# A planned transformer block on eight cores: the timetable is laid out anew, with the lock between VectorE and GpSimd in the plan

## The chip, the cores and the metric

The kernel runs on all 8 cores of one Trainium2 chip, each with 4 of the 32 images. The cores don't talk to each other. The metric is the device time of the slowest core, in microseconds (us), as the median over runs.

## The reference

Each image is 56 x 56 tokens of 64 channels. Three layers follow each other:

```python
# 1. windowed attention with shifted 7x7 windows, 8 heads of 8, then an MLP
win = windows(roll(ln1(x)));  q, k, v = win @ qkv_w.T + qkv_b      # 49 tokens per window
attn = softmax(q * s @ k.T + bias[rel_index] + mask) @ v
x = x + roll_back(attn @ proj_w.T + proj_b)
x = x + ln3(gelu(ln2(x) @ fc1_w.T + fc1_b)) @ fc2_w.T + fc2_b
# 2. linear attention over the whole image, 16 heads of 4
n = ln(x); q, k, v = split(n @ W_qkv.T);  k, v = ln(k), ln(v)       # unbiased std
kv = k.T @ v / 3136
x = x + gelu((q @ kv + n) @ W_proj.T + b_proj) + n
# 3. mixture of 8 experts, the best 2 of each token
n = ln(x); w = top2(softmax(n @ Wr + br))
x = x + sum_e w_e * (gelu(ln(n) @ W1[e] + b1[e]) @ W2[e] + b2[e])
```

Layer 2 needs the sum `kv` over all tokens of an image before any token of that image can go on.

## The kernel before

**Tiling.** A tile holds two windows, 98 tokens on the partitions. A group is four tiles (392 tokens). An image has 8 groups, a core has 4 images, so there are 32 groups. All work is done group by group, in about 180 small steps for each.

**Front and back.** The front of a group is layer 1 and the sums for layer 2: statistics and normalization (`st1`, `mv1`, `z`), q, k, v, the scores, a softmax, the projection (`x1`), a second norm (`z2`), the MLP, a third norm (`u`), and the part of `kv` (`kvn`, `Gs`). When an image's 8 fronts are done, four small steps on TensorE (`mixp0` to `mixp3`) and four on VectorE (`mixd0` to `mixd3`) make its mixing matrix. Then the image's backs can run: `lp`, `t2` (sum into `tu`), `stx`, `xn`, the router, the products of all experts (`in0` to `in15`, each a pair of float16 products, high and low part of the weights; `out0` to `out3`, eight float32 products each), `yg0` to `yg3`, the sums `ya0` to `ya2`, `comb`, `fin` (writes `yo`) and the store `sto`. So a core does the fronts of its first image alone, then fronts of an image mixed with backs of the one before, and at the end backs alone.

**Who does what.** VectorE normalizes: `z` at L1227, `z2` and `u` at L1215, `xn` at L1383, four instructions each, one for each tile. It expands keys for two tiles (`keA`, writes `kexp`, L1234), adds the bias to the scores out of PSUM (`sb0` to `sb3`, write `sc`, L1251), and sums at L1373 into `tu`. GpSimd (POOL) takes the reciprocal roots (`r2` adds an epsilon to the variance, `pw2` raises to the power -0.5, L1505 and L1511; `ru`, `pwu` and others likewise), subtracts the maxima of the softmax (`sub0` to `sub3`, L1539), expands keys for the other two tiles (L1531), builds the bias for the first image's groups (`bi`, L1490), and sums experts (L1601 to L1607). ScalarE does exp, GELU, square roots and copies, SyncE issues all loads and stores. The steps hand over through semaphores, one for each kind of product.

**The order.** Each engine runs its steps in one fixed order, written out when the program is made. It comes from `TIMETABLE`, a table in the source (L106 and on) with a due time for each step of each group in hundredths of a microsecond. Only the order of the entries within an engine counts on the chip; no engine waits for an hour. The same due times deal out the eight banks of PSUM: a step of TensorE that needs a bank takes the one whose last reader is due first, and waits for that reader's semaphore.

```python
ORDER = {eng: [(step, n) for _, step, n in sorted(
    (due(step, n), step, n) for step in (FRONT[eng] + " " + BACK[eng]).split() ...)]
...
b = min(holder, key=lambda b: holder[b][0])
bank_of[use, n], freed_by[use, n] = ps[b], holder[b][1]
holder[b] = (due(reader, n), (signal.split(":")[0], n, int(signal.split(":")[1])))
...
def program(eng, steps):
    for step, n in ORDER[eng]:
        steps[step](Group(n))
```

Of the kernel before, what the change touches and what calls it, by code (L numbers as in the profile page):

```python
# [42 lines left out]
def constants():  # L43
# [64 lines left out]
    hot: 2065  # L108
    csum: 3879
    eoff: 3996  # L110
    zT: 4770 5175 5705 6091 8831 9998 11648 13667 14824 17178 18152 19941 21561 23353 30014 32197 34306 37216 40568
        43117 45686 46749 49454 53503 56476 59379 61836 63428 67274 69642 74798 75673
    k: 4908 5313 5881 6852 8986 10474 11785 14102 15469 17503 18428 20599 21746 23531 30604 32923 35268 38108 40902
        43472 46535 48961 51208 54420 56646 60141 62468 65233 67751 71711 75211 77226
    q: 4941 5430 5999 7054 9020 10507 11819 14220 15541 17694 18779 20654 21779 25290 31435 34067 35735 38739 41408
        44356 48398 49421 52047 55147 57885 60800 63541 66302 69352 73307 76155 77260
    v: 4975 5346 5914 6918 9086 10540 11877 14135 15871 17557 18862 20841 21812 25323 31543 34599 36498 39531 42555
        45743 48451 49678 53113 55255 58005 60908 63574 66335 70189 73617 76188 77486
    s0: 5083 5523 6229 7465 9222 10881 12212 14732 16070 17828 19612 21469 23258 28871 31685 34326 35923 39357 42362
        45279 48609 49586 52316 55897 58590 61587 63844 66513 69920 73701 76374 78086  # L120
    s1: 5201 5788 7088 7946 10287 11128 13355 15002 16653 18335 19961 22700 24926 29730 32487 34852 36953 40588 42659
        46442 48995 50492 53523 56198 58944 62723 64987 66932 70314 73997 77007 78428
    pT0: 6562 7582 8654 10102 11220 13447 15686 17022 18501 20200 22268 24401 29064 32217 34100 36202 40382 42780
        43873 48776 50941 52928 56290 58271 61856 63659 66684 70407 74233 76702 78601 80477
    pT1: 6609 7657 8712 10147 11350 13574 15731 17066 18581 20247 22365 24704 29155 32343 34145 36246 40427 42827
        44007 48821 50986 52973 56335 58318 61901 63704 66728 70452 74278 76754 78646 80686
    pT2: 6691 7711 8788 10190 11394 13624 15774 17110 18631 20325 22408 24748 29198 32390 34188 36290 40471 42870
        44054 48864 51029 53016 56379 58361 61944 63747 66788 70495 74322 76797 78690 80730
    pT3: 6736 7785 8851 10233 11962 13723 15817 17198 18725 20388 22507 24873 29280 32433 34252 36333 40514 42914
        44266 48907 51154 53059 56422 59194 61988 63790 67097 70538 74365 76840 78973 80773  # L130
    o0: 6790 7839 8916 10379 12015 13799 15956 17251 18947 20453 22581 25176 29389 32792 34758 36583 40680 43023 44976
        49087 51953 53277 56495 59248 62041 64267 67373 70648 74499 76894 79078 80827
    o1: 6813 7861 8939 10402 12038 13821 15978 17274 18969 20476 22604 25199 29411 32814 34781 36605 40702 43045 44998
        49110 51976 53300 56518 59270 62064 64395 67396 70670 74521 76917 79257 80849
    o2: 6832 7881 8959 10422 12058 13841 15998 17294 18989 20547 22623 25218 29431 32834 34800 36625 40722 43065 45018
        49129 51995 53320 56538 59290 62121 64442 67416 70690 74541 76936 79277 80869
    o3: 6885 7913 9053 10441 12180 14069 16017 17471 19008 20566 22667 25238 29450 32854 34820 36644 40742 43085 45037
        49149 52015 53339 56557 59347 62140 64462 67435 70709 74560 76975 79297 80928
    oT: 7002 8038 9170 10625 12304 14253 16162 17641 19283 20688 22820 26816 29678 32994 34945 36841 40850 43235 45227
        49280 52245 53451 56903 59526 62416 64935 67625 70859 74708 77100 79535 81136  # L140
    onT: 7180 8297 9421 10834 13040 14519 16560 17933 19536 20926 23015 27402 29976 33232 35698 37236 41179 43434
        45706 49548 52497 53694 57182 59799 62685 65195 67916 71134 74982 77449 79882 81445
    proj: 7302 8420 9597 10973 13275 14653 16746 18073 19704 21048 23139 27758 30637 33434 35843 37864 41329 43620
        45940 49764 52646 53843 57402 60042 62866 65761 68038 71336 75131 77737 80234 81595
    z2T: 8091 9314 11265 12833 14312 16050 17536 19041 20632 22560 24362 28447 31665 34232 36894 39071 42341 44429
        47268 50585 53427 54798 58569 60780 63936 66605 68878 72296 76134 78554 80998 82753
# [1699 lines left out]
```

How the kernel before makes its waits and increments, by code:

```python
        def now(eng, name, g, d=0, t=None):  # L668
            if g.n + d >= 0:
                eng.wait_ge(S[name], count(name, g, d, t))
# [30 lines left out]
        def take(eng, use, g):  # L702
            if freed_by[use, g.n]:
                name, n, t = freed_by[use, g.n]
                if name == "mix":
                    eng.wait_ge(mix_dve, 4 * (n // GROUPS) + t + 1)
                else:
                    now(eng, name, Group(n), 0, t)
# [19 lines left out]
        @block.sync  # L729
        def _(sp):
            sp.dma_start(cs[:, :], cst).then_inc(weights_in, 16)
            sp.dma_start(packed[:, :], wts).then_inc(weights_in, 16)
            sp.dma_start(relb, rel.partition_broadcast(128)).then_inc(rel_in, 16)
            sp.dma_start(xg[:, 0:1, :], x[0:1, :, 0:GT, :].rearrange("o p t c -> p o (t c)")).then_inc(x_in, 16)
            for half in range(2):
                sp.dma_start(w1raw[C * half:C * (half + 1), :], w1).then_inc(experts_in, 16)
            sp.wait_ge(cleared, 1)
            for w in range(2):
                sp.dma_start(mask_sb[w * C:w * C + WA, 0:TILES * WA].rearrange("q (p k) -> q p k", k=WA),
                             amask.rearrange("(p w) q k -> w q p k", w=2)[w]).then_inc(mask_in, 16)
# [3 lines left out]
            def load_x(g):  # L745
                if g.n == 0:
                    return
                sp.wait_ge(x_in, 16 * g.n)
                now(sp, "x1_ready", g, -XBUF)
                j = g.j % GROUPS
                sp.dma_start(xg[:, g.j % XBUF:g.j % XBUF + 1, :],
```

## Time and profile before

| | before |
|---|---|
| median of 3 runs | 1089.04 us (1087.43 to 1092.77) |
| the profiled execution | 1090.63 us |
| its span (slowest core, core 3) | 1088.9 us |
| spans of the 8 cores | 1075.0 to 1088.9 us |
| granted TensorE clock, mean of a core | 0.926 to 0.944 |
| instructions | 29979 |

The span is from the first to the last instruction on one core. The profiler takes one execution. TensorE's weight loads (PEld) overlap its products (PE), and the busy time of an engine counts overlapping instructions once. A wait inside an instruction counts as its duration.

### The profile page before, as it was taken

The page shows a single profiled execution, that of the slowest core. Times are in us where ns is not written, and L with a number is a line of the kernel's source. Part 1 is how long each engine was busy: PE and PEld are TensorE (multiplying, and loading weights), DVE is VectorE, ACT ScalarE, POOL GpSimd, SP SyncE. Part 2 cuts the span into 40 slices and gives each one's busy share as a digit, 9 for nine tenths or more (in the row PEclk, how much of TensorE's full clock was granted, in tenths as well). Part 3 has the DMA queues.
Part 4 walks back from the last instruction along what each step waited for, and adds up shares of the span by engine and source line. Part 5 has one row for each costly group of instructions (what it writes and reads, how often), then busy time and mean ns, then how long its engine had stood idle before and what let it go on. Part 6 is the DMA issues. An engine that isn't in the chain of part 4 may idle for free. (4 is left out here: it accounts for less than half of the span.)

```text
span 1088.9 us, 29979 instructions; the slowest of 8 cores (1075.0 to 1088.9 us)
## 1 busy us (share of the span) xinstructions
PE 915.1 (84%) x9876; PEld 604.0 (55%) x9876; DVE 859.1 (79%) x3375; ACT 758.7 (70%) x1449; POOL 658.2 (60%) x1134
## 2 busy tenths in 40 slices
PE   4657787787888997999879899888998989889997
PEld 2545676565645564666556565555655655444443
DVE  4589899998977789788887999889886987574443
ACT  0335577685686896877778788878787977656664
POOL 2777866665765667566755666567566654375432
PEclk9687888898789999899989999999999999999999
DMA  7000000000022101201111001111111012112322
GB/s 170 16 2 9 6 10 5 9 6 9 2 54 55 36 14 36 64 14 35 39 39 39 24 28 33 40 39 38 37 39 36 12 40 56 34 40 69 75 70 59
DMA packets 31076, 39.10 MB, mean 36 GB/s; under 512 B 7364, under 2 KB 30404, under 8 KB 30660
## 3 DMA queue, kind: packets, MB, share of 16 engines
q1 hardware_dynamic: 30924, 37.19, 13.6%
q8 instruction: 81, 1.33, 0.5%
q14 instruction: 71, 0.58, 0.2%
HBM read 33.49 MB, written 3.69 MB: 34 GB/s over the span
## 5 line engine op out<-in xcount | busy, mean ns | idle before, releaser
L1753 ACT ACTIVATE ht<-ps,packed 128x392 f32<-128x392 f32 x512 | 270.0, 590 | 44.4 <-PE ps L1066 32.7
L1076 PE MATMUL ps<-ht,we 128*64 128x392 f32 x1024 | 194.0, 505 | 7.6 <-ACT ht L1753 5.5
L1066 PE MATMUL ps<-xs,we_hi 128*128 128x392 f16 x512 | 174.1, 340 | 8.5 <-DVE yg L1439 4.4
L1066 PE MATMUL ps<-xs,we_lo 128*128 128x392 f16 x512 | 172.5, 337 | 0.0
L1539 POOL TENSOR_TENSOR sc<-sc,mx 113x392 f32<-113x392 f32 x128 | 107.7, 855 | 48.6 <-DVE mx L1256 48.1
L1076 PEld LDWEIGHTS ps<-ht,we 128*64 128x64 f32 x1024 | 65.5, 136 | 85.5 <-issue 64.2
L1439 DVE SCALAR_TENSOR_TENSOR yg<-ps,packed,gb 128x392 f32<-128x392 f32 x128 | 76.9, 612 | 42.6 <-DMA gb<-gates 31.9
L1511 POOL TENSOR_TENSOR rs<-ve,cs 98x4 f32<-98x4 f32 x96 | 99.7, 1039 | 11.2 <-DVE z L1227 1.7
L1066 PEld LDWEIGHTS ps<-xs,we_hi 128*128 128x128 f16 x512 | 51.7, 101 | 67.4 <-issue 19.9
L915 PE MATMUL ps<-cs,pr 113*98 113x113 f32 x512 | 72.6, 291 | 14.4 <-ACT pr L1669 8.2
L1505 POOL TENSOR_TENSOR ve<-mv,cs 98x4 f32<-98x4 f32 x96 | 21.8, 227 | 99.8 <-DVE mv L1209 99.7
L1628 ACT ACTIVATE pt<-ps 98x392 f32<-98x392 f32 x128 | 58.8, 500 | 30.4 <-PE ps L915 29.7
L1251 DVE TENSOR_TENSOR sc<-ps,bias 113x392 f32<-113x392 f32 x128 | 67.8, 551 | 14.4 <-PE ps L904 8.4
L904 PE MATMUL ps<-kexp,qs 32*64 32x196 f32 x1024 | 62.0, 359 | 15.7 <-DVE kexp L1234 8.1
L915 PEld LDWEIGHTS ps<-cs,pr 113*98 113x98 f32 x512 | 57.4, 143 | 24.7 <-issue 11.0
L1256 DVE TENSOR_REDUCE mx<-sc 113x8 f32<-113x392 f32 x128 | 66.8, 545 | 0.0
L1227 DVE TENSOR_SCALAR z<-xg,less,rs 98x64 f32<-98x64 f32 x128 | 53.6, 479 | 13.3 <-POOL zhl L1526 7.9
L1066 PEld LDWEIGHTS ps<-xs,we_lo 128*128 128x128 f16 x512 | 51.3, 100 | 21.5 <-issue 1.9
L1601 POOL TENSOR_TENSOR yg<-yg 128x392 f32<-128x392 f32 x32 | 32.9, 1029 | 49.5 <-DVE yg L1439 49.5
L984 PE MATMUL ps<-packed,hnt 128*98 128x64 f32 x512 | 51.3, 255 | 0.2
L984 PEld LDWEIGHTS ps<-packed,hnt 128*98 128x98 f32 x512 | 48.5, 170 | 5.3 <-issue 3.7
L904 PEld LDWEIGHTS ps<-kexp,qs 32*64 32x64 f32 x1024 | 35.7, 140 | 26.5 <-issue 17.7
(211 smaller groups left out, 2341.5 us busy)
## 6 DMA issues: line engine op xcount, KB each, us to landing
gb<-gates SPq DMA_DIRECT2D x128, 196.0 KB, 4.2
xg<-in_x SPq DMA_DIRECT2D x32, 98.0 KB
out_y<-yo SPq DMA_DIRECT2D x32, 98.0 KB
bias<-in_rel SPq DMA_DIRECT2D x1, 1200.5 KB, 12.8
bias<-in_w SPq DMA_DIRECT2D x2, 512.0 KB
packed<-in_wts SPq DMA_DIRECT2D x1, 871.5 KB, 7.9
gb<-in_amask SPq DMA_DIRECT2D x2, 300.1 KB
we<-in_w SPq DMA_DIRECT2D x1, 512.0 KB
```

The costliest lines, as they stand in the source:

```text
L904: last = pe.matmul(bank(f"s{pair}{half}", g)[C * w:C * (w + 1), 4 * WA * t2:4 * WA * (t2 + 1)], qs[chans, WA * t:WA * t + C], kexp[chans, ...
L915: last = pe.transpose(bank(f"pT{t}", g)[0:TOK, 128 * hp:128 * hp + ROWS], pr[0:ROWS, 2 * pair + half, 4 * WA * t2 + TOK * hp2:4 * WA * t2 ...
L984: last = pe.matmul(bank("fc2", g)[0:TOK, C * t:C * (t + 1)], hnt[:, t, h, :], wf2[:, h, :], start=(h == 0), stop=(h == 1))
L1066: last = pe.matmul(bank(f"in{b}", g)[:, 0:GTOK], we1[half][:, 128 * b:128 * (b + 1)], xs[:, g.j % 2, :], start=(half == 0), stop=(half == 1))
L1076: last = pe.matmul(bank(f"out{p}", g)[C * e:C * (e + 1), 0:GTOK], we2[:, b, :], ht[:, b % 8, :], start=(h == 0), stop=(h == 1), skip_group ...
L1251: dve.tensor_tensor(sc[0:ROWS, i, :], bank(f"s{i // 2}{i % 2}", g)[0:ROWS, 0:HEADS * WA], bias[0:ROWS, 4 * (g.j % GROUPS) + i, :], ALU.add ...
L1256: dve.tensor_reduce(mx[0:ROWS, i, :], sc[0:ROWS, i, :].rearrange("p (h k) -> p h k", k=WA), AX, ALU.max)\
L1439: dve.scalar_tensor_tensor(out=yg[:, p, :], in0=bank(f"out{p}", g)[:, 0:GTOK], scalar=be2[:, p:p + 1], in1=gb[:, p, :], op0=ALU.add, op1=A ...
L1511: pool.tensor_tensor(rs[L][:, g.j % 2, :], ve[L][:, g.j % 2, :], k("minushalf")[0:TOK], ALU.pow)\
L1539: pool.tensor_tensor(s, s, mx[0:ROWS, i, :].unsqueeze(2).to_broadcast([ROWS, HEADS, WA]), ALU.subtract)\
L1628: act.activation(dst, src, ACT.Copy, scale=scale).then_inc(S[signal], 1)
L1753: act.activation(ht[:, b % 8, :], bank(f"in{b}", g)[:, 0:GTOK], ACT.Gelu, bias=be1[:, b:b + 1], scale=1.0 / WSCALE).then_inc(S["h_ready"], 1)
```

## The change

Every entry of `TIMETABLE` gets a new due time. The new times come from a planner that knows that certain instructions of VectorE and the instructions of GpSimd can't run at once; they also rest on other prices for TensorE's steps. The lists of steps, the steps' code and the rule for banks stay as they are. What differs in the program is the order of the steps within each engine, and the banks. The diff has 749 lines; this is its core, with the entries that are spoken of below.

```diff
@@ -105,376 +105,376 @@
 TIMETABLE = """
...
-    in0: 25408 27062 28797 31032 35016 37626 39766 43137 46020 48702 51879 54724 57810 60377 63467 66420 68898 71637
...
-    in1: 25445 27120 28834 31069 35053 37663 39803 43198 46057 48739 51916 54761 57848 60414 63504 66457 68935 71674
...
-    z: 3315 4190 5145 5701 8280 9544 11378 13388 14493 16839 17788 19276 21239 23040 24000 28774 31688 34527 36967
...
-    u: 11241 12155 13477 14766 16003 18313 20122 20923 22751 25686 27391 30162 33293 36678 38270 41246 45131 45980
...
-    mixd0: 22714 43217 64375 86092
...
-    t2: 24176 24386 24514 24627 24740 35122 35338 38412 43877 45551 47888 51003 53833 57145 59958 63073 65288 67367
...
-    fin: 27846 29946 32148 34703 38735 41063 43420 47393 49345 53334 55711 59015 61500 64081 67430 70928 72899 74545
-        76731 81123 83836 85366 86705 88686 90240 91196 93001 94187 95559 97229 98360 99613
...
-    pw2: 7664 8807 10900 12168 13812 15360 17185 18522 20172 21976 23535 28080 31136 33749 36340 38676 41650 43927
...
+    in0: 27254 28892 30653 32468 35959 38657 40716 43940 47129 49760 52946 55668 58704 61442 64351 67438 69692 72116
...
+    in1: 27313 28925 30708 32502 35992 38690 40749 43974 47162 49793 52979 55702 58737 61475 64384 67471 69725 72149
...
+    z: 2353 3864 4243 4532 9495 10109 12260 13713 15476 17611 18696 20655 22214 24643 25051 30454 33817 36551 38394
...
+    u: 11632 12918 14280 15930 17293 19423 21271 22658 24128 27206 28502 32220 35202 37988 39886 42264 46293 47177
...
+    mixd0: 24733 44194 65848 86369
...
+    t2: 26007 26114 26255 26382 26673 28620 29969 31916 44852 46874 48503 51331 54542 58489 60665 64511 66581 68864
...
+    fin: 30017 31753 33300 36308 39810 42158 44273 48390 50602 54167 57089 60532 62960 65688 68261 70837 74446 74924
+        76918 81954 84096 85946 86401 89201 90806 91739 93185 93919 95159 96399 97621 98610
...
+    pw2: 8287 9397 11716 12820 14364 16185 17843 19506 21093 23012 24433 29299 32447 35616 37303 40191 42789 45199
...
```

## Rows read from the trace of the kernel before

**Rows 1.** The page's first part: busy us of each engine (share of span).

```profile
PE 915.1 (84%) x9876; PEld 604.0 (55%) x9876; DVE 859.1 (79%) x3375; ACT 758.7 (70%) x1449; POOL 658.2 (60%) x1134
```

**Rows 2.** Stages of the span: length, busy us of each engine, TensorE's granted clock, DMA.

```profile
core 3: us, PE busy (x) PEld busy (x) DVE busy (x) ACT busy (x) POOL busy (x), PEclk, DMA share, GB/s
100.00:330.00 230.00, 185.29 (x2354) 142.89 (x2352) 209.55 (x828) 162.23 (x294) 155.72 (x260) 0.85 0.05 14
330.00:780.00 450.00, 398.75 (x4583) 265.98 (x4580) 383.66 (x1550) 353.36 (x675) 287.17 (x500) 0.97 0.14 36
780.00:950.00 170.00, 152.34 (x1574) 93.92 (x1571) 133.68 (x524) 134.00 (x257) 93.43 (x164) 0.99 0.13 35
950.00:1089.00 139.00, 120.19 (x804) 60.79 (x802) 65.77 (x297) 83.19 (x180) 62.25 (x127) 0.97 0.24 61
```

**Rows 3.** By line, t1s and yo: durations min/median/max ns, first and last start.

```profile
L1354 DVE COPY t1s<-ps x4: 195/208/222, 260.9 to 946.0; 65x64 f32<-65x64 f32 x4
L1446 DVE TENSOR_TENSOR yo<-ps,tu x32: 356/414/426, 319.4 to 1086.1; 98x256 f32<-98x256 f32 x32
```

**Rows 4.** Groups of VectorE instructions: busy us, mean ns of one | idle before.

```profile
L1251 DVE TENSOR_TENSOR sc<-ps,bias 113x392 f32<-113x392 f32 x128 | 67.8, 551 | 14.4 <-PE ps L904 8.4 <-ACT pr L1669 5.7
...
L1227 DVE TENSOR_SCALAR z<-xg,less,rs 98x64 f32<-98x64 f32 x128 | 53.6, 479 | 13.3 <-POOL zhl L1526 7.9 <-POOL less L1520 5.2
L1215 DVE TENSOR_SCALAR z<-x,mv,rs 98x64 f32<-98x64 f32 x128 | 46.5, 424 | 4.1 <-POOL rs L1511 3.7
...
L1215 DVE TENSOR_SCALAR u<-tt,mvu,rsu 98x64 f32<-98x64 f32 x128 | 43.0, 397 | 4.2 <-POOL rsu L1511 3.9
L1383 DVE TENSOR_SCALAR xn<-tu,mvx,v 98x64 f32<-98x64 f32 x128 | 40.1, 375 | 3.3 <-POOL v L1580 3.3
...
L1234 DVE TENSOR_TENSOR kexp<-kt,cs 128x392 f32<-128x392 f32 x32 | 32.0, 1001 | 3.8 <-ACT kt L1628 3.8
...
L1373 DVE TENSOR_TENSOR tu<-gp,tu 98x256 f32<-98x256 f32 x32 | 18.0, 561 | 5.1 <-ACT gp L1723 4.9
```

**Rows 5.** The same lines one by one: durations min/median/max ns, first and last start.

```profile
L1251 DVE TENSOR_TENSOR sc<-ps,bias x128: 500/552/567, 52.9 to 864.2; 113x392 f32<-113x392 f32 x128
L1227 DVE TENSOR_SCALAR z<-xg,less,rs x128: 210/303/4430, 33.2 to 801.1; 98x64 f32<-98x64 f32 x128
L1215 DVE TENSOR_SCALAR z<-x,mv,rs x128: 272/307/2356, 83.8 to 904.2; 98x64 f32<-98x64 f32 x128
L1215 DVE TENSOR_SCALAR u<-tt,mvu,rsu x128: 281/307/2018, 129.1 to 930.1; 98x64 f32<-98x64 f32 x128
L1383 DVE TENSOR_SCALAR xn<-tu,mvx,v x128: 282/306/1843, 287.0 to 1041.0; 98x64 f32<-98x64 f32 x128
L1234 DVE TENSOR_TENSOR kexp<-kt,cs x32: 527/567/8855, 42.7 to 852.7; 128x392 f32<-128x392 f32 x32
L1373 DVE TENSOR_TENSOR tu<-gp,tu x32: 353/415/2366, 277.7 to 996.4; 98x256 f32<-98x256 f32 x32
```

**Rows 6.** Timeline at 61 us (start, length); last line, who waited for kexp.

```profile
61.04 8.86 DVE L1234 TENSOR_TENSOR kexp<-kt,cs 128x392 f32<-128x392 f32 x1 [0.83 <-ACT kt L1628]
61.42 3.65 POOL L1490 TENSOR_TENSOR bias<-ht,gb 113x392 f32<-113x392 f32 x4
...
65.03 0.84 POOL L1531 TENSOR_TENSOR kexp<-kt,cs 128x392 f32<-128x392 f32 x1
...
65.83 3.64 POOL L1490 TENSOR_TENSOR bias<-ht,gb 113x392 f32<-113x392 f32 x4
...
  PE ps L904: 8.1, 1
```

**Rows 7.** Timeline of TensorE in the tail: start, length.

```profile
1002.08 0.33 PE L1066 MATMUL ps<-xs,we_hi 128*128 128x392 f16 x1
1002.25 0.33 PE L1066 MATMUL ps<-xs,we_lo 128*128 128x392 f16 x1
```

**Rows 8.** Groups of TensorE and ScalarE instructions: busy us, mean ns | idle before, releasers.

```profile
L1066 PE MATMUL ps<-xs,we_hi 128*128 128x392 f16 x512 | 174.1, 340 | 8.5 <-DVE yg L1439 4.4 <-ACT ht L1753 1.2 <-DVE x L1277 1.0
...
L1718 ACT ACT_TABLE_LOAD x31 | 39.8, 1283 | 0.7 <-DVE kvss L1325 0.2
```

More of the change, by code:

```diff
@@ L107 @@
 TIMETABLE = """
[L108 to L146, printed above, removed]
@@ new lines @@
+    mixp0: 24642 44130 65761 86325
+    mixp1: 24820 44299 65898 86405
+    mixp2: 24966 44410 65977 86579
+    mixp3: 25060 44519 66116 86679
+    lp: 25228 25365 25581 25718 25852 26661 26697 26732 44724 45814 48246 51153 54354 57782 60358 63453 66372 67754
+        70232 74900 75976 76601 79265 83972 86894 86930 86998 87067 87103 87516 87552 87588
+    xnT: 27132 28709 29758 31881 35354 37968 39786 43453 46939 49110 51268 54975 57493 60927 63254 66693 69095 71417
+        74267 77060 78658 80030 82824 85708 88039 88708 90470 90781 91294 92584 94124 95808
@@ new lines @@
+    mv1: 2105 2707 3236 3836 8147 8990 11403 12886 14548 16662 18029 19704 20951 22983 24558 27467 32454 35704 37454
+        39763 43039 45414 47769 51303 54471 55878 59110 61486 64693 67396 69379 72909
+    z: 2353 3864 4243 4532 9495 10109 12260 13713 15476 17611 18696 20655 22214 24643 25051 30454 33817 36551 38394
+        40540 43401 46072 48959 51975 55051 56717 59848 62597 65759 68774 71333 73985
+    pos1: 2955
+    wcen: 3316
+    eb: 3954
+    keA: 4332 5014 5560 7430 10554 11510 13111 15319 17212 18484 20535 22090 23736 26937 32337 34230 36651 39985 42427
+        44790 47984 50555 52445 56325 58385 61438 63906 66665 69452 72650 76041 77561
@@ new lines @@
+    mvu: 10498 11591 13802 15566 16335 19147 20796 22414 23330 25754 27893 31866 34921 37572 39546 41764 45680 46907
+        49379 53161 56252 57841 61358 63535 66712 69833 72402 74866 78602 80873 83017 84742
+    u: 11632 12918 14280 15930 17293 19423 21271 22658 24128 27206 28502 32220 35202 37988 39886 42264 46293 47177
+        50466 53352 57000 58027 61707 63817 66899 70534 72750 75107 78943 81258 83222 84943
+    ul: 12535 13416 14980 16744 17468 20100 21917 22851 24600 27695 28742 32829 35445 38361 40095 42537 46487 47844
+        50665 53711 57174 58191 61871 64060 67080 71159 72955 75347 79621 81439 83433 85122
@@ new lines @@
+    zl: 2938 4165 4454 5135 9743 10978 12643 14091 15739 17780 18957 20817 22418 24969 25735 30746 34623 36726 39027
+        42201 44647 47080 49276 52382 55461 58426 60694 63202 66014 69263 71536 75978
+    w1lo: 3467
+    keB: 4374 5055 5933 8207 10683 11552 13152 14661 16283 18606 19940 21837 23920 25927 32140 34507 36471 39433 42347
+        44710 48297 50385 52486 55762 58111 61791 64431 66501 68605 73213 76082 77712
+    bi: 4652 5198 6014 6375 7069 7471 8734 10193
+    sub0: 5601 6736 7901 9145 10898 12151 13975 16363 17941 19673 21191 23277 25487 31225 33190 35720 37908 41434
+        43811 46613 50036 51895 53738 57317 59968 62876 65409 67869 70454 73805 76801 78863
```

654 lines of the change are left out of this document (332 added, 322 removed).

## Prediction

> **What bounds the kernel now.** I read the page's busy times first: TensorE (PE) 84% of the span, VectorE (DVE) 79%, ScalarE 70%, GpSimd (POOL) 60% [rows 1]. No engine is full over the whole, so an average names no bound. The stages say more [rows 2]. From 100 to 330 us VectorE is busy 209.55 of 230 us, while TensorE has 185.29 at a granted clock of 0.85. From 330 on TensorE leads, with 398.75 of 450 and 152.34 of 170 (clock 0.97 and 0.99), and VectorE follows with 383.66 and 133.68. From 950 to the end, with expert work alone, TensorE has 120.19 of 139 and VectorE half of it. So VectorE bounds the front, both the middle, TensorE the tail.
>
> Next I set the chip against the timetable in the code, whose entries are hundredths of a microsecond (the last `fin` is 99613, thus 996.1 us). The copy into `t1s` is step mixd0, the write of `yo` is step fin [rows 3]. The timetable has the first mixd0 at 227.1, and it starts at 260.9: 33.8 us late. The first fin: 319.4 against 278.5, 40.9 late. The last mixd0: 946.0 against 860.9, 85.1 late. The last fin: 1086.1 against 996.1, 90.0 late. So the chip loses 41 us in the first 319 us, 44 in the middle and 5 in the tail.
>
> What makes it late? Compare the mean of a VectorE instruction [rows 4] with its median [rows 5]; one shape should take one time. z of the first norm has mean 479 and median 303 ns, 128 times: 22.5 us beyond the usual. z of the second norm, 424 against 307: 15.0. u, 397 against 307: 11.5. xn, 375 against 306: 8.8. kexp, 1001 against 567, 32 times: 13.9. The sum into tu, 561 against 415: 4.7. Together 76 us. All of them read SBUF alone. The sum `sc`, with an input in PSUM, has no such excess: no duration of 128 is above 567, the mean is 551 [rows 4, 5]. What holds the others is to be seen at 61 us [rows 6]: kexp starts at 61.04 and lasts 8.86 us, just as long as GpSimd runs nine instructions one behind another (61.42 to 69.47), and it ends when GpSimd pauses. So a VectorE instruction of this kind doesn't run beside GpSimd's; it waits, and the wait stands in its own duration. Everything queued behind it on VectorE waits too, and TensorE's score products waited 8.1 us for this kexp [rows 6].
>
> Beside it stands a rule: the Trainium skill, SBUF, "Who interferes with whom", says that a VectorE instruction with two SBUF inputs, or in a two-port mode, shares a port pair with GpSimd, and that whoever issues first has it for one whole instruction. The trace agrees on who is hit, and not on the length, which was nine instructions. By the rule kexp's 8.86 us would have been under 1, the 76 us would be 68, and the no-change rival below would come out 8 us lower.
>
> **The change part by part.** Nothing is computed otherwise; both timetables have the same 5,681 entries. What changes is the order within each engine, and the PSUM banks, which are dealt out from the same entries.
>
> The plan. A step's planned price is the smallest distance from one of its entries to its engine's next entry; summed over all executions VectorE goes from 717 to 719 us and GpSimd from 672 to 656, about the same. TensorE falls from 902 to 792: an expert's pair of products (in0 to in1 in the diff) is 0.37 us before and mostly 0.33 after. The trace settles which is true: products follow each other every 0.17 us (1002.08, 1002.25), 0.33 a pair, where the clock is full [rows 7]. The old plan had 12% of room on TensorE, the new one has none.
>
> Then I laid each VectorE step over the GpSimd steps of its plan. Before, z stands under GpSimd work for 78% of its time, z2 75, u 65, xn 85, keA 95, t2 67. After, it is 6, 5, 5, 5, 11 and 11. The new plan puts them where GpSimd is still, and its end already holds that cost: last fin 986.1 against 996.1, with the first mixd0 at 247.3, the first fin at 300.2 and the last mixd0 at 863.7.
>
> The sum is made against the profiled execution, 1090.6 us with a span of 1088.9. Its last fin starts at 1086.1 [rows 3], so 4.5 us lie behind that. New plan: 986.1 + 4.5 = 990.6, plus what the chip will be late.
>
> Late by the lock. The plan is packed: of 289 longer steps of this kind, 209 have a GpSimd entry right at their end. One stands in the diff: u of the third group at 142.80, and GpSimd's pw2 of the fifth group at 143.64, though its r2 (142.46, 0.34 long) is done at 142.80. On the chip nothing keeps pw2 back; if it is first, u waits, and behind it on VectorE all the rest. A mean GpSimd instruction is 658.2 us / 1134 = 0.58 us [rows 1], so all 209 lost would be 121 us. The bounds are nothing and the 76 us of today, the nearest measurement. I take a third of the 121, 40 us, since many of the ties are held by data too: GpSimd's ru must wait for mvu, which the new order puts behind z.
>
> Late by the clock. Some 580 of TensorE's 792 us lie behind 330 us; at the 0.97 granted there [rows 2] they take 18 us more. VectorE shares that bound, so I take half, 9 us, with 0 and 18 as the bounds. In the front the clock was 0.85, but VectorE's 91% covers it; without that cover the some 200 us of products there would take 35 us more, and this is the slower rival's cause.
>
> Banks: one is reused in the order of due times by the same rule. The experts' products waited 4.4 us for yg and 1.2 for ht in all [rows 8]; I cost the new deal at nothing, with 5 us either way.
>
> Tables: ScalarE reloads one whenever its function changes kind, 1283 ns each. By the order the old timetable has 96 loads and the new one 96 (31 ahead of the square root, as in the trace [rows 8]; then 29). Nothing. SyncE's queue: 50 of 161 entries move, four places at most, and GpSimd issues no DMA. I cost that at nothing; the 5 us of the banks stand for it too.
>
> Sum: 990.6 + 40 + 9 = 1039.6. The profiled run stands 1.6 above the median of 1089.0, so 1038, said as 1040.
>
> **The rivals.**
> First: the plan holds to the letter, 990.6 - 1.6 = 989 us. For it: the old plan's lateness of 90 is little more than the 76 of the lock. Against it: the ties and the clock. 8%.
>
> Second: the lock goes on costing what it costs, at other places. 986.1 + 76 + 18 + 4.5 - 1.6 = 1083, the sum's upper bounds; with the 5 us for banks or the queue it is 1088, no change. For it: GpSimd has as much to do, and the order binds each engine to itself, never VectorE to GpSimd. Against it: in the front, where most is lost, six in ten of these steps would have to meet GpSimd that the plan keeps clear. 9%.
>
> A rule speaks for this second one: the Trainium skill, SBUF, "Who interferes with whom", says that issue order decides who blocks. Taken strictly, a plan that fixes each engine's own order can't choose the winner.
>
> Third, slower: the first image comes late and nothing wins it back. The new order has the first mixd0 20.2 us later (247.3 for 227.1), for the sake of a faster middle and tail. If TensorE's clock of 0.85 in the front, with no room left in its prices, makes this stage late by the same 33.8 us, it comes at 281.1; if the rest then takes what it took (1086.1 - 260.9 = 825.2), the last fin is at 1106.3 and the time 1109. Against it: VectorE, not TensorE, set the front. It decides when the last fin is over 105 us late on its plan. 13%.
>
> **How the numbers follow.** The forecast has 70%, with a range of its own of 1008 to 1075 (19 to 86 us late). Faster by over 0.5% is 70 + 8 = 78%; within 0.5%, about what a measurement of this kernel can tell from nothing, 9%; slower 13%. The range of 8 in 10 takes in the second rival and leaves out most of the first and all of the third: 1005 to 1094.
>
> **What would show it.** Right: the first mixd0 near 265, the first fin near 315, the last fin near 1036; a mean of z (first norm) under 400 ns; no kexp of 8.9 us; VectorE's instructions and GpSimd's taking turns. Wrong: z, u and xn with today's means (second rival); the first mixd0 after 275 (third); or short means and yet a late end, with TensorE idle in the middle for ScalarE or for a bank, which would make the plan's order, not the lock, the cause.

## The result and the profile after

The changed kernel takes 1098.13 us (median of 20 executions, 1088.71 to 1155.34), the kernel before in the same rounds 1088.72 us (median of 20, 1085.89 to 1101.13). The ratio of the changed kernel to the one before is 1.0058, with a 95% interval of 1.0033 to 1.0084: it is slower by 0.6%. 1040 us and a range of 1005 to 1094 were forecast. Now and then an execution falls into a slower state, in which the cores of one die take some per cent longer (4 of the changed kernel's 20 did something of the kind); ratios leave such executions out and are made from means, so that 1.0058 is not the quotient of the two medians.

The profiled execution takes 1095.59 us, with a span of 1093.8 us on the slowest core, core 1. The eight spans go from 1079.9 to 1093.8 (before: 1075.0 to 1088.9). The mean granted clock of a core is 0.913 to 0.926 (before: 0.926 to 0.944). Where this text gives a time at the lower of the two levels (1.2 GHz, half of 2.4), it is worked out from this mean: (1 - clock) x 2 x span. On core 1 that is 0.085 x 2 x 1093.8 = 186 us.

First the page's busy time of each engine, then the stages by the same cuts as in [rows 1, 2]:

```profile
PE 933.5 (85%) x9876; PEld 608.1 (56%) x9876; DVE 850.2 (78%) x3375; ACT 762.2 (70%) x1449; POOL 650.9 (60%) x1134
```

```profile
100.00:330.00 230.00, 184.69 (x2364) 147.50 (x2364) 197.79 (x799) 153.29 (x278) 141.57 (x237) 0.81 0.02 6
330.00:780.00 450.00, 403.64 (x4412) 259.50 (x4413) 379.63 (x1510) 351.98 (x666) 279.80 (x497) 0.95 0.13 36
780.00:950.00 170.00, 159.45 (x1686) 99.58 (x1685) 139.30 (x572) 141.06 (x273) 103.47 (x186) 0.99 0.16 44
950.00:1094.00 144.00, 130.32 (x871) 63.89 (x869) 72.80 (x328) 91.81 (x194) 64.63 (x131) 0.97 0.22 60
```

The whole of the packed plan brought VectorE from 859.1 to 850.2 us of busy time. TensorE runs the same instructions and is busy for 18 us more, at a clock of 0.81 from 100 to 330 us and 0.95 from 330 to 780, where [rows 2] have 0.85 and 0.97. Between 100 and 330 us VectorE gets through 799 instructions where it got through 828.

Next the copy into `t1s` (mixd0) and the write of `yo` (fin), which stand in [rows 3] for before:

```profile
L1354 DVE COPY t1s<-ps x4: 209/214/221, 283.5 to 958.9; 65x64 f32<-65x64 f32 x4
L1446 DVE TENSOR_TENSOR yo<-ps,tu x32: 355/416/425, 342.5 to 1091.1; 98x256 f32<-98x256 f32 x32
```

Against the plans, on the slowest core of each:

| us | first mixd0, late | to the last mixd0, late | to the last fin, late | late in all |
|---|---|---|---|---|
| before | 260.9 (plan 227.1), 33.8 | 685.1 (633.8), 51.3 | 140.1 (135.2), 4.9 | 90.0 |
| after | 283.5 (247.3), 36.2 | 675.4 (616.4), 59.0 | 132.2 (122.4), 9.8 | 105.0 |

The new plan asks for a front 20.2 us longer and gives 30.2 back behind it. The chip pays the whole price, 22.6 us, and gives back 17.6. That is +5.0 us at the last fin, in one execution of each.

Now the groups of VectorE, to be read beside [rows 4], and the durations of two of them beside [rows 5]:

```profile
L1227 DVE TENSOR_SCALAR z<-xg,less,rs 98x64 f32<-98x64 f32 x128 | 44.2, 406 | 9.8 <-POOL zhl L1526 6.8 <-POOL less L1520 3.1
L1383 DVE TENSOR_SCALAR xn<-tu,mvx,v 98x64 f32<-98x64 f32 x128 | 43.2, 400 | 3.9 <-POOL v L1580 3.9
L1215 DVE TENSOR_SCALAR z<-x,mv,rs 98x64 f32<-98x64 f32 x128 | 41.7, 387 | 2.9 <-POOL rs L1511 2.7
L1215 DVE TENSOR_SCALAR u<-tt,mvu,rsu 98x64 f32<-98x64 f32 x128 | 37.3, 353 | 6.7 <-POOL rsu L1511 6.4 <-issue 0.2
L1234 DVE TENSOR_TENSOR kexp<-kt,cs 128x392 f32<-128x392 f32 x32 | 32.6, 1020 | 9.4 <-ACT kt L1628 9.4
L1373 DVE TENSOR_TENSOR tu<-gp,tu 98x256 f32<-98x256 f32 x32 | 16.4, 512 | 4.5 <-ACT gp L1723 4.4
```

```profile
L1227 DVE TENSOR_SCALAR z<-xg,less,rs x128: 215/303/3632, 23.0 to 828.3; 98x64 f32<-98x64 f32 x128
L1234 DVE TENSOR_TENSOR kexp<-kt,cs x32: 497/555/11004, 46.8 to 865.8; 128x392 f32<-128x392 f32 x32
```

The medians are those of before; the means are still far above them. Mean less median, times the count: z 13.2 us, z of the second norm 10.6, u 6.3, xn 11.9, kexp 14.9, tu 3.1, in all 60 us. Before it was 76. This sum is called the lock's excess from here on. It fell by 16 us in all, but rose by 1 for kexp and by 3 for xn. The longest kexp, 11.0 us, stands here in the timeline of the same place as [rows 6]:

```profile
61.26 3.25 POOL L1539 TENSOR_TENSOR sc<-sc,mx 113x392 f32<-113x392 f32 x4
...
61.94 11.00 DVE L1234 TENSOR_TENSOR kexp<-kt,cs 128x392 f32<-128x392 f32 x1 [1.82 <-ACT kt L1628]
...
64.46 0.85 POOL L1531 TENSOR_TENSOR kexp<-kt,cs 128x392 f32<-128x392 f32 x1
...
65.26 7.26 POOL L1490 TENSOR_TENSOR bias<-ht,gb 113x392 f32<-113x392 f32 x8
72.86 1.02 DVE L1251 TENSOR_TENSOR sc<-ps,bias 113x392 f32<-113x392 f32 x2
```

GpSimd runs thirteen instructions on end, and kexp ends just behind the last of them, at 72.9 us. The timetable has this kexp (keA of the third group) at 55.60 us and the first of the four subtractions (sub0 of the first group) at 56.01, right behind it; the two groups' biases follow at 60.14 and 63.75, without a pause in the plan either. On the chip the subtractions began at 61.26, while ScalarE's kt still kept VectorE waiting (1.82 us, the bracket), and kexp, at 61.94, came behind them. So what was lost was the place ahead of one step, and the price was the whole run.

### The profile page after: what moved, and what is told of

It is laid out like the page before. It is cut to its first block, busy times and chain, and to the rows that moved or that the text cites. A ratio compares the mean times of both kernels' runs of the same rounds, so it can differ in the third digit from the quotient of the medians.

```text
span 1093.8 us, 29979 instructions; the slowest of 8 cores (1079.9 to 1093.8 us)
## 1 busy us (share of the span) xinstructions
PE 933.5 (85%) x9876; PEld 608.1 (56%) x9876; DVE 850.2 (78%) x3375; ACT 762.2 (70%) x1449; POOL 650.9 (60%) x1134
## 4 chain that ended last, share of the span: by engine, by line
PE 48%; DVE 18%; ACT 8%; issue 7%; DMA 7%; SPq 1%; POOL 1%; DVEq 0%; POOLq 0%; ACTq 0%
PE ps L1076 12%; PE ps L1066 10%; DMA gb<-gates 4%; PE ps L915 3%; PE ps L984 2%; PE ps L904 2%; PE ps L964 2%; DVE sc L1251 2%; PE ps L1084 2%; DMA gates<-gtt 2%; PE ps L949 2%; PE ps L927 2%; PE ps L845 1%; DVE mx L1256 1%; DVE yg L1439 1%
## 5 line engine op out<-in xcount | busy, mean ns | idle before, releaser
L1076 PE MATMUL ps<-ht,we 128*64 128x392 f32 x1024 | 197.2, 507 | 1.5 <-ACT xs L1628 0.7
L1066 PE MATMUL ps<-xs,we_hi 128*128 128x392 f16 x512 | 173.7, 339 | 20.4 <-DVE yg L1439 5.5
L1539 POOL TENSOR_TENSOR sc<-sc,mx 113x392 f32<-113x392 f32 x128 | 106.8, 847 | 33.8 <-DVE mx L1256 33.5
L904 PE MATMUL ps<-kexp,qs 32*64 32x196 f32 x1024 | 65.2, 377 | 6.8 <-DVE kexp L1234 5.5
L984 PE MATMUL ps<-packed,hnt 128*98 128x64 f32 x512 | 55.3, 266 | 3.1 <-ACT hnt L1628 3.1
L984 PEld LDWEIGHTS ps<-packed,hnt 128*98 128x98 f32 x512 | 52.6, 182 | 8.7 <-issue 6.5
L1299 DVE BATCH_NORM_STATS2 st<-hid 98x6 f32<-98x256 f32 x128 | 46.4, 410 | 9.3 <-ACT hid L1697 8.9
L1227 DVE TENSOR_SCALAR z<-xg,less,rs 98x64 f32<-98x64 f32 x128 | 44.2, 406 | 9.8 <-POOL zhl L1526 6.8
## 6 DMA issues: line engine op xcount, KB each, us to landing
bias<-in_rel SPq DMA_DIRECT2D x1, 1200.5 KB, 12.1
```

What stands on the lines that cost most here:

```text
L904: last = pe.matmul(bank(f"s{pair}{half}", g)[C * w:C * (w + 1), 4 * WA * t2:4 * WA * (t2 + 1)], qs[chans, WA * t:WA * t + C], kexp[chans, ...
L984: last = pe.matmul(bank("fc2", g)[0:TOK, C * t:C * (t + 1)], hnt[:, t, h, :], wf2[:, h, :], start=(h == 0), stop=(h == 1))
L1066: last = pe.matmul(bank(f"in{b}", g)[:, 0:GTOK], we1[half][:, 128 * b:128 * (b + 1)], xs[:, g.j % 2, :], start=(half == 0), stop=(half == 1))
L1076: last = pe.matmul(bank(f"out{p}", g)[C * e:C * (e + 1), 0:GTOK], we2[:, b, :], ht[:, b % 8, :], start=(h == 0), stop=(h == 1), skip_group ...
L1539: pool.tensor_tensor(s, s, mx[0:ROWS, i, :].unsqueeze(2).to_broadcast([ROWS, HEADS, WA]), ALU.subtract)\
```

## The experiments

In every table below "mixd0" and "last fin" are the start of the first `t1s` and of the last `yo`, as the median over the eight cores of the profiled execution. By it, before has 259.9 and 1081.1, after 281.4 and 1083.4. The time of the kernel is that of the slowest core: the median core is only 2.3 us later in these two executions, and the rest is a wider spread. A ratio is always to the kernel before, run in the same rounds. Over the executions of the kernel before in the rounds of the experiments, the span of the median core lies between 1077.8 and 1083.9 us, with its middle at 1080.7; the execution of before that is shown here has 1083.8. So a difference of 3 us between two of these medians says nothing by itself, and a gain against before may look up to 3 us too large.

### Binding GpSimd to VectorE in the new order

The theory: the plan keeps VectorE's exclusive steps clear of GpSimd, and nothing on the chip does. So each step of GpSimd first waits for the steps of VectorE that the timetable has before it. In after_held a step of VectorE counts as before it if it also ends before it in the plan:

```diff
+ALONE = dict(z=("z_ready", 89), z2=("z2_ready", 89), u=("u_ready", 89), xn=("xn_ready", 89), keA=("kexp_dve", 47),
+             z2l=("z2lo_ready", 33), ul=("ulo_ready", 33), xl=("xlo_ready", 33), t2=("t2_ready", 33))
+held = dict.fromkeys(ALONE, -1)
+POOL = []
+
+def hold(eng, step, n):
+    for alone, (signal, cost) in ALONE.items():
+        m = max((m for m in GROUPS_ALL if due(alone, m) + cost <= due(step, n)), default=-1)
+        if m > held[alone]:
+            held[alone] = m
+            now(eng, signal, Group(m))
...
 def program(eng, steps):
     for step, n in ORDER[eng]:
+        if eng == "pool":
+            hold(POOL[0], step, n)
         steps[step](Group(n))
...
+POOL.append(pool)
```

`ALONE` names the steps of VectorE that can't run beside GpSimd, with the signal that each gives when it is done and its length in the plan; `now` waits for that signal.

> The new order, and GpSimd is made to keep to it: before a step of GpSimd it waits for every VectorE step of the kind that can't run beside it (z, z2, u, xn, keA, z2l, ul, xl, t2) that the timetable ends before it. Theory one (the lock is lost again on the chip because nothing binds GpSimd to VectorE): the mean of z of the first norm falls from 406 to under 330 ns, the lateness of the last fin on its plan falls from 105 to about 55 us, time about 1050, 4% under before. Theory two (the order was laid out for a TensorE at full clock, and the chip's is slower and runs at half clock in the first 300 us longer than before): z gets short, but the time stays within 1% of the new kernel's 1098, or is above it. A time above 1115 would say that the extra waits cost more than the lock.

Measured: 1084.63 us against 1086.34, ratio 0.9969 (0.9952 to 0.9986). The excess is 40 us; mixd0 277.6, last fin 1075.1. The sign is that of theory one, the size is not: 0.3% and not 4%, a mean z of 352 ns and not under 330, and the last fin of the slowest core 100.7 us late and not 55. The means say in part why:

```profile
L1241 DVE TENSOR_SCALAR z<-xg,less,rs 98x64 f32<-98x64 f32 x128 | 37.2, 352 | 10.5 <-POOL zhl L1541 7.3 <-POOL less L1535 3.2
...
L1248 DVE TENSOR_TENSOR kexp<-kt,cs 128x392 f32<-128x392 f32 x32 | 29.0, 907 | 11.9 <-ACT kt L1643 11.9
```

kexp's excess is 11 us still. Wherever the plan itself lets the two overlap a little, this condition binds nothing; the kexp of the timeline above is such a one (55.60 + 0.47 ends behind 56.01). after_bound therefore drops the end and binds by the starts:

```diff
-        m = max((m for m in GROUPS_ALL if due(alone, m) + cost <= due(step, n)), default=-1)
+        m = max((m for m in GROUPS_ALL if due(alone, m) < due(step, n)), default=-1)
```

> The new order with GpSimd bound more tightly than in the held kernel: a step of GpSimd waits for every one of the nine kinds of VectorE step that stands anywhere before it in the timetable, those that overlap it there too (the keA step at 55.6 us under the bias sums is one; in the held kernel one kexp still took 8.4 us). Lock theory: no kexp over 2 us, the lock's excess on VectorE falls from 64 to under 45 us, the first mixd0 from 277 to about 270, the time from 1085 to about 1075. If the time does not move although the excess falls, what is left of the lateness is not the lock's.

Measured: 1081.45 us against 1087.91, ratio 0.9864 (0.9828 to 0.9900). This ratio rests on two executions, so the kernel was run again:

> The kernel of after_bound once more, in five rounds, since its first interval rested on few executions. If what it gained is the binding of GpSimd's steps to VectorE's, the ratio to the kernel before comes out between 0.980 and 0.993 again, last fin of the median core near 1064 and the products of VectorE (z, u, xn) near 325 to 335 ns. If the first result was a lucky chip, the ratio is that of after_held, 0.995 to 1.000. The second theory, that the gain is the front's alone (first mixd0 at 267 where the changed kernel has 281), expects last fin later than 1070 with mixd0 at 267.

Measured: 1077.49 us against 1086.42, ratio 0.9899 (0.9871 to 0.9926). Mixd0 267.3, last fin 1061.3 (267.2 and 1063.8 the first time). Of the lock theory's marks only "no kexp over 2 us" fails: the longest took 4.1 us, and 5.5 the first time. The profile of this run (its lines stand 14 further down, up to the steps of ScalarE):

```profile
PE 941.5 (88%) x9876; PEld 613.5 (57%) x9876; DVE 802.4 (75%) x3375; ACT 762.6 (71%) x1449; POOL 643.3 (60%) x1134
```

```profile
L1229 DVE TENSOR_SCALAR u<-tt,mvu,rsu 98x64 f32<-98x64 f32 x128 | 34.5, 331 | 8.3 <-POOL rsu L1526 8.3
L1229 DVE TENSOR_SCALAR z<-x,mv,rs 98x64 f32<-98x64 f32 x128 | 34.0, 328 | 6.3 <-POOL rs L1526 6.3
L1397 DVE TENSOR_SCALAR xn<-tu,mvx,v 98x64 f32<-98x64 f32 x128 | 33.4, 324 | 6.7 <-POOL v L1595 6.6
L1241 DVE TENSOR_SCALAR z<-xg,less,rs 98x64 f32<-98x64 f32 x128 | 33.3, 323 | 11.6 <-POOL zhl L1541 7.6 <-POOL less L1535 4.0
...
L1248 DVE TENSOR_TENSOR kexp<-kt,cs 128x392 f32<-128x392 f32 x32 | 23.5, 733 | 11.6 <-ACT kt L1643 11.6
```

```profile
L1368 DVE COPY t1s<-ps x4: 208/212/221, 264.6 to 937.2; 65x64 f32<-65x64 f32 x4
L1460 DVE TENSOR_TENSOR yo<-ps,tu x32: 361/418/425, 324.1 to 1068.8; 98x256 f32<-98x256 f32 x32
```

VectorE is 48 us less busy than in the changed kernel. Of its idle time some moved up in the last columns: u now waits 8.3 us for `rsu` (6.4 unbound), so GpSimd's roots come later, by far less than the stalls were long. The excess is 17 us. The lateness of the last fin on its plan is 82.7 us (1068.8 against 986.1), 22.3 less than the 105.0 unbound, for 43 us less of excess. So the binding is worth 1.6 to 2.0% under the new order (1.0058 against 0.9864 and 0.9899), and this is the fastest version of all that ran complete.

What the front won, in the groups cut to the time ahead of the first mixd0. First after (0 to 283 us), then after_bound_again (0 to 265):

```profile
L1227 DVE TENSOR_SCALAR z<-xg,less,rs 98x64 f32<-98x64 f32 x54 | 21.6, 460 | 9.4 <-POOL zhl L1526 6.8 <-POOL less L1520 2.7
L1234 DVE TENSOR_TENSOR kexp<-kt,cs 128x392 f32<-128x392 f32 x13 | 20.7, 1593 | 6.8 <-ACT kt L1628 6.8
```

```profile
L1241 DVE TENSOR_SCALAR z<-xg,less,rs 98x64 f32<-98x64 f32 x56 | 13.5, 303 | 10.6 <-POOL zhl L1541 7.6 <-POOL less L1535 3.1
L1248 DVE TENSOR_TENSOR kexp<-kt,cs 128x392 f32<-128x392 f32 x13 | 11.1, 852 | 8.8 <-ACT kt L1643 8.8
```

z is at its usual time there, kexp at little over half of its mean unbound. On these two cores the excess of all six kinds ahead of mixd0 fell from 25 to 5 us, and mixd0 came 18.9 us earlier (283.5, 264.6). Behind it the excess fell from 33 to 12 us up to the last mixd0, and that stretch became 2.8 us shorter (675.4, 672.6). But these are the slowest core of each execution, not the same core, and the second is the one with the longest such stretch of its eight. The medians over the cores, in a table below, have 14.1 us in the front and 7.9 in the middle.

### The same binding in the old order

before_bound has the same lines as after_bound in the kernel before, by the old due times.

> The kernel before with the same binding by its own timetable, whose plan lets GpSimd run under these steps for 65 to 95% of their time. Theory one in its strict form (a bound GpSimd helps only with an order laid out for it): slower than 1086, by 1% or more, since GpSimd now waits where the plan had no such wait. If it is faster by as much as the new order is, the layout adds nothing and the binding is all.

Measured: 1085.08 us against 1087.91, ratio 0.9979 (0.9962 to 0.9995). It was expected to be slower by 1% or more, and isn't. Mixd0 is 253.8, last fin 1076.6.

```profile
L1241 DVE TENSOR_SCALAR z<-xg,less,rs 98x64 f32<-98x64 f32 x128 | 40.6, 378 | 21.0 <-POOL less L1535 12.0 <-POOL zhl L1541 8.7 <-issue 0.3
```

The excess went from 76 to 28 us, more than anywhere else, and bought 0.2%. z now sits idle for 21.0 us ahead of it (13.3 in [rows 4]), 12.0 of them for GpSimd's `less` (5.2). The old order puts GpSimd's work over VectorE's; if it is made to wait, the wait moves.

Now excess and lateness can be set side by side, stage by stage, as medians over the eight cores:

| us | excess ahead of the first mixd0 | first mixd0 | excess from there to the last mixd0 | that stretch |
|---|---|---|---|---|
| before | 35 | 259.9 | 40 | 684.6 |
| before_bound | 11 | 253.8 | 16 | 686.7 |
| after | 26 | 281.4 | 32 | 669.6 |
| after_bound_again | 5 | 267.3 | 12 | 661.7 |

In the old order 24 us less of excess in the front brought mixd0 6 us forward, and 24 less in the middle brought nothing. In the new order 20 less in the front brought 14 us, and 20 less in the middle brought 8. So a stall is never lateness one for one here, and what it is worth depends on the order it stands in. Order and binding are worth something only together: the new order alone is 0.6% slower, the binding alone 0.2% faster, both 1.0 to 1.4% faster.

### Is it TensorE, or its clock?

The change raised the time at the lower clock from 148 us to 178 on the median core. Two runs take work off TensorE, and then four give it more. Less work: the low half of the experts' first products is left out, in the kernel before and in the changed one. The output lacks those products.

```diff
-                for half in range(2):
+                for half in range(1):
...
-                                     start=(half == 0), stop=(half == 1))
+                                     start=True, stop=True)
```

> The kernel before, with the low half of the experts' first weights left out (512 products of 0.165 us, so TensorE has 85 us less to do); the result is rounded more coarsely for it. It is the yardstick for the next run. Both theories: faster; where TensorE bounds (tail, part of the middle) about half of 85 us is seen, so about 1045 to 1060.

> The new order with the same products left out. Theory two (TensorE is what the new order is late on): it gains more from it than the kernel before does, by 15 us or more, so it ends at or under the kernel before with light products. Theory one (lock): it gains what the kernel before gains, within 5 us, and stays 5 to 10 us behind it.

Measured: 1.0006 (0.9984 to 1.0029) and 1.0055 (1.0023 to 1.0087). 512 products of 0.17 us are gone and neither kernel is faster; both theories had expected the first at 1045 to 1060. The time at the lower clock rose from 148 to 193 us and from 178 to 235 (the last as the median over the executions behind the ratio). By the same executions the median core's span is 1081 us in both. Before has 1081 without the cut and the changed kernel 1086, so there the median core won 5 us, and the slowest core, which is the time, nothing.

More work: products whose result is thrown away are added among TensorE's steps, to fill its idle time in the front. after_awake has four behind the waits of five steps, after_idle_filled and before_idle_filled two ahead of the waits of ten:

```diff
-AWAKE, AWAKE_PRODUCTS = range(2, 11), 0
+AWAKE, AWAKE_PRODUCTS = range(2, 14), 2
...
+                stay_awake("zT", g)
                 now(pe, "zT_ready", g)
```

> The new order with 4 more products of 256 columns, thrown away, ahead of each of q, v, proj, fc10 and kv in the groups 2 to 12, so that TensorE idles less in the first 300 us, where the granted clock was 0.79 and 0.81. Theory two: the granted clock there rises to 0.9 or more, and the first mixd0 comes at least 8 us earlier than 281; time down by 5 to 10 us from 1098. Theory one: the clock rises, and mixd0 does not come earlier than 279, or later for the 20 products a group (about 2 us of TensorE's time each group).

> The new order, with 2 products of 256 columns, thrown away, ahead of the waits (not behind them, as in the run before) of ten steps of TensorE (zT, q, v, onT, proj, z2T, fc10, uT, kv, G) in the groups 2 to 13, so that they run in time in which TensorE would wait. Theory two (TensorE is on the path that sets the new kernel's end, and pays there for stretches at half clock): half-clock time of a core falls from 178 us to under 140, the first mixd0 from 281 to under 276, the time from 1098 to about 1090. Theory one (only the lock counts): no gain, or 2 to 10 us lost.

> The same filling in the kernel before. There TensorE is less on the path (VectorE is), so both theories: half-clock time falls from 147 us, and the time moves by less than 4 us from 1086, or gets longer. The gain of the new order over this one in the same filling is what tells the theories apart.

> The same binding, and the filling of TensorE's idle time in the groups 2 to 13. Filling alone brought the first mixd0 from 281.4 to 272.8 (median core). If clock and lock are two separate costs of the front, they add: the first mixd0 comes near 262, and the last fin of the median core some 6 us earlier than in the run before. If they are one cost, no more than 2 us.

| | ratio (95%) | mixd0 | last fin | lower clock |
|---|---|---|---|---|
| after_awake | 1.0119 (1.0088 to 1.0151) | 282.4 | 1089.7 | 139 |
| after_idle_filled | 1.0070 (1.0034 to 1.0106) | 272.8 | 1081.9 | 128 |
| before_idle_filled | 1.0011 (1.0000 to 1.0022) | 260.1 | 1080.8 | 113 |
| after_bound_idle_filled | 1083.41 us (5 executions; before 1087.91) | 264.4 | 1062.2 | 121 |

Ahead of the waits, the fillers take 50 us off the time at the lower clock in the new order (the clock from 100 to 330 us is 0.91 for 0.81), and the first mixd0 is 8.6 us earlier, as theory two had it; by the last fin 1.5 us are left, and the time, for which it had 1090, is 0.7% above before. In the old order they take 35 us off (0.94 for 0.85) and move nothing. With the binding the gain in the front is 3 us, so the two costs of the front don't add. The clock holds a part of the front of the new order, no more than some 9 us of what 50 us less can show; no run here became faster by it. That it has no part in the rest isn't shown, since 113 to 139 us at the lower clock remain in every one of these. Behind the waits the fillers cost 6 us, and mixd0 isn't earlier.

### A plan of one's own

A list scheduler of mine laid the same steps out twice, with the lock in the plan, once with TensorE's products at the full clock (plan to 950 us), once at a slower one (plan to 994). Here the first, with its own times for every step:

```diff
-    mixd0: 24733 44194 65848 86369
+    mixd0: 24545 42464 62593 82480
```

> A timetable laid out again by a simple list scheduler of my own: each engine takes the earliest step that can start, in the new timetable's priority; VectorE's exclusive steps and GpSimd's never overlap in it; TensorE's steps at full clock. It ends at 950 us on its own plan. Theory two: it is as late as the new order or more, 1090 to 1130, since it is packed tighter. Theory one: 1050 or less.

> The same scheduler and lock, with TensorE's steps priced 12% higher, as in the timetable before. It ends at 994 us on its own plan. Theory two (the price of TensorE is what the new order had wrong): faster than the run with full-clock prices by 10 us or more. Theory one: within 5 us of it or slower.

Measured: 1190.58 us, ratio 1.0951 (1.0930 to 1.0971), and 1192.63, 1.0944 (1.0904 to 1.0984). They were expected at 1090 to 1130 or under 1050, and fail as a test of the price of TensorE's products: my scheduler left out ScalarE's table loads, and these kernels have 114 and 117 of them (1283 ns each) where the others have 96. Those 18 and 21 more are 23 and 27 us of ScalarE; what the rest of the some 94 us is, the runs don't show. What they do show is that the time at which a plan ends says little: one of 950 and one of 994 us end on the chip at the same 1177 (last fin), 227 and 183 late.

### What holds the rest

after_bound_again is still 82.7 us late, with 17 of excess, so 65 us at the least are something else. To find their holder, the bound kernel was made lighter in one engine at a time, then in two and in three. bound_light_tensor leaves out the low products as above. bound_light_scalar has a plain copy for the exponential, the root and the tanh, so that 94 of ScalarE's table loads are gone; its output lacks the three functions. bound_light_vector takes the maxima of the scores over every second key.

```diff
-                act.activation(kvsd[:, :], kvss[:, :], ACT.Sqrt, scale=1.0 / (LD - 1)).then_inc(S["kv_sd"], 1)
+                act.activation(kvsd[:, :], kvss[:, :], ACT.Copy, scale=1.0 / (LD - 1)).then_inc(S["kv_sd"], 1)
...
-                dve.tensor_reduce(mx[0:ROWS, i, :], sc[0:ROWS, i, :].rearrange("p (h k) -> p h k", k=WA), AX, ALU.max)\
+                dve.tensor_reduce(mx[0:ROWS, i, :], sc[0:ROWS, i, :].rearrange("p (h k) -> p h k", k=WA)[:, :, ::2], AX, ALU.max)\
```

> after_bound with the low half of the experts' first products left out: 512 products of 0.17 us, some 85 us of TensorE's work less. after_bound stands at 0.986 and 0.990 of before. If what is still late there is TensorE's, the ratio falls to between 0.95 and 0.97; if it is as in after_light_products (the clock gives back what the work saves), it stays within 0.984 to 0.994.

> after_bound with the exponential, the square root and the tanh replaced by a plain copy of the same size, so that ScalarE keeps the one table of its GELU: some 90 table loads of 1.28 us, 117 us of its work, are gone. If what is still late is ScalarE's (the plan's steps wait behind table loads), the ratio falls to between 0.95 and 0.97. If ScalarE stands beside the path, it stays within 0.984 to 0.994. The theory that TensorE's time at half clock sets the pace expects no more than 0.98.

> after_bound with the maxima of the scores taken over every second key: 128 instructions of 544 ns come down to about 280, 34 us of VectorE's work less, none of it of the kind that waits for GpSimd. If VectorE still sets the pace of the front and the middle, the ratio falls by up to 0.03, to between 0.955 and 0.975; if TensorE and the hand-overs do, it stays within 0.984 to 0.994.

> after_bound with both: the low half of the experts' first products left out (85 us of TensorE) and ScalarE kept to one table (117 us of ScalarE). Alone they gave 0.9816 and 0.9766 where after_bound has 0.986 and 0.990, thus some 7 and 12 us. If each engine covers the other, both together give far more than the sum: a ratio under 0.955. If the reliefs add, 0.965 to 0.972. If the order's hand-overs hold the rest, it is no better than the better one, 0.972 to 0.978.

> bound_light_two with the maxima over every second key as well (34 us of VectorE by the count of instructions). Alone the lighter VectorE gave nothing, 0.9848. If it was covered by the other two, it now shows with 10 to 30 us, a ratio of 0.94 to 0.96; if VectorE isn't on the path under this order, the ratio is that of bound_light_two within 0.004.

| | busy less (profile) | ratio (95%) | last fin |
|---|---|---|---|
| after_bound, twice | | 0.9864, 0.9899 | 1061.3 |
| bound_light_tensor | PE 49 us | 0.9816 (0.9780 to 0.9852) | 1053.5 |
| bound_light_scalar | ACT 126 us | 0.9766 (0.9732 to 0.9800) | 1050.7 |
| bound_light_vector | DVE 17 us | 0.9848 (0.9810 to 0.9886) | 1062.5 |
| bound_light_two (tensor, scalar) | PE 47, ACT 127 us | 0.9682 (0.9597 to 0.9766) | 1047.2 |
| bound_light_three | PE 78, ACT 130, DVE 21 us | 0.9638 (0.9559 to 0.9716) | 1035.1 |

The page's busy times of bound_light_three:

```profile
PE 863.7 (83%) x9364; PEld 560.8 (54%) x9364; DVE 781.7 (75%) x3375; ACT 632.8 (61%) x1355; POOL 643.2 (62%) x1134
```

No engine is the holder. The reliefs of TensorE and ScalarE roughly add: 7.8 and 10.6 us at the last fin alone, 14.1 together, and the last expectation of bound_light_two (under 0.955, if each covers the other) is ruled out by 0.9597. VectorE is less clear. Its relief brings nothing alone, and 12.1 us on top of the other two, so they may cover it; but the ratios of two and three engines overlap, and in between them the time at the lower clock fell from 225 to 182 us. In all, 229 us of work off three engines take 26 us off the last fin, 0.11 us for each.

The page of after_bound_again has the chain of work that ended last, as shares of the span:

```profile
PE 53%; DVE 13%; ACT 8%; DMA 8%; issue 7%; POOL 4%; SPq 2%; DVEq 0%; POOLq 0%; ACTq 0%
```

It goes through every engine, and through transfers too, 5 of their 8% for the gates (`gb<-gates`), which each group writes out and reads back. No run made these transfers shorter or took out a hand-over between engines. So the 65 us seem to lie along a path that changes engine often, and which waits on it cost them stays open.

## Why the prediction was wrong

**What bounds the kernel.** That GpSimd stalls VectorE's steps is confirmed: with the binding the means of z, u and xn fall to within 25 ns of their medians, and only kexp's stays far above (733 against 556). That the stall of 76 us makes the lateness of 90 is the error under the forecast. Ahead of the first mixd0 35 us of excess stood beside 33.8 us of lateness, and in the middle 40 beside 51.3; but before_bound removed 48 us of the excess and brought 4.5 at the last fin. The two sums were near to each other by chance.

**The plan.** The price of the longer front is right: 20.2 us in the plan, 21.5 on the median core. The gain behind it, 30.2, came to 17.6.

**Late by the clock: the step that failed.** "I take half, 9 us, with 0 and 18 as the bounds." With the lock's term of 40 this 9 had to hold all lateness of the new order that isn't the lock's. With the lock bound away down to 17 us of excess, the last fin is still 82.7 us late. If the last 17 us cost at the rate of the 43 before them (22.3 us), they are 9 of it; this is an estimate, and it leaves some 74 us where the prediction had 9. Two tests say that TensorE and its clock don't hold it alone: 50 us less at the lower level gave 1.5 us at the last fin, and 512 products less gave nothing, or 7.8 us under the binding. It stands for the most part in the middle: 59.0 us late unbound and 56.2 bound on the slowest cores (675.4 and 672.6, against 616.4), 53.2 and 45.3 on the median ones. The old plan had that lateness too, 51.3 us, and keeps it in before_bound (686.7 - 633.8 = 52.9 on the median core) with 16 us of excess there in place of 40. The prediction put all of it down to the lock. What makes it stays open.

**Late by the lock.** "I take a third of the 121, 40 us", between 0 and 76. As a stall it is 60; as lateness, by the binding, 22 us and an estimated 9 more. So the stalls were put too low, and as each was worth about half of its length at the end, the term of the sum came out about right or a little high; that is luck. The price was wrong too: a lost tie was put at one mean GpSimd instruction, 0.58 us, and the kexp above lost its place to one subtraction and waited through thirteen instructions. [rows 6] had shown nine. That data hold many of the ties was the guess.

**Banks and tables.** The experts' first products waited 5.5 us for yg and 5.0 for ht (4.4 and 1.2 in [rows 8]). With the third entry, `sc` 3.6 now and `x` 1.0 before, it is 14.1 against 6.6, and all idle time ahead of them is 20.4 against 8.5. All four are readers of the banks into which TensorE writes its products, so the new deal of the banks is in it, and 7.5 us more is outside the 5 either way. Whether it came through to the end isn't shown. The tables are right: 96 loads in both, 29 of them ahead of the square root.

```profile
L1066 PE MATMUL ps<-xs,we_hi 128*128 128x392 f16 x512 | 173.7, 339 | 20.4 <-DVE yg L1439 5.5 <-ACT ht L1753 5.0 <-DVE sc L1251 3.6
...
L1718 ACT ACT_TABLE_LOAD x29 | 37.2, 1283 | 2.8 <-DVE kvss L1325 2.3
```

**The rivals.** The third, with 13%, named the place: mixd0 at 281.1, measured 283.5 on the slowest core and 281.4 on the median one. It set the turning point at 105 us late; it was 105.0. Its cause was given as TensorE's clock without VectorE's cover. That is a part of it: of the 34 us that mixd0 is late on the median core, the fillers take off 8.6 and the binding 14.1, and both together 17.0, so half stays even then. Its size, 1109, was too high, because 17.6 of the 30.2 us behind the front were paid back. The second rival was right that the stalls go on (60 us of 76) and that an order on each engine can't choose who goes first. As a sum it came out at 1083 to 1088, and the execution profiled is 1095.59.

**The signs that it named.** Those for being right failed: mixd0 283.5 and not near 265 (over 275, the third rival's mark), first fin 342.5 and not 315, mean z 406 and not under 400, a kexp of 11.0 us. The second rival's mark, today's means, came half true: z fell from 479 to 406 and u from 397 to 353, xn rose from 375 to 400. The last sign, short means and yet a late end, is what the bound kernel shows.

## What to carry to other kernels

A plan that keeps two engines from meeting is worth what the program enforces: if order is fixed only within an engine, add the waits that tie the two engines where the plan separates them, and measure order and ties together, as neither told the worth of the other. Don't read a stall as lateness: binding it away gave back 22 us of 43 in the new order and 4.5 of 48 in the old, though in the old one both sums had looked alike. Test what a stall is worth before a forecast rests on it. And where an old plan is late, ask for how much of it the cause at hand has been shown to answer; here the new plan kept the rest of the old one's lateness, and paid for a longer front at once.

## What the runs showed of the hardware

In two places of the traces a VectorE instruction that waits for GpSimd waits through a whole run of GpSimd instructions that follow each other without a gap: 8.86 us over nine [rows 6] and 11.0 us over thirteen, of 0.8 to 0.95 us each. The Trainium skill, SBUF, "Who interferes with whom", has the one that issues first hold the shared pair for its whole instruction; the traces agree that it is exclusive, and the wait here was not over with one instruction.

Less work for TensorE didn't make the kernel faster: with 512 products of 9,876 left out, the time at the lower of its two clock levels rose by 45 us in one kernel and by 57 in the other, and the ratio to before was 1.0006 and 1.0055. Under the binding the same cut gave 0.9816, where it was 0.9864 and 0.9899.
